# Expert weights fetched into two buffers by turns, and new duration constants behind the order of the streams

**Profile.** The page is one execution under the profiler, slowest core; times in us unless marked ns, Lnnn a source line. Parts: engine busy times, 40 slices in busy tenths (PEclk is TensorE's granted clock), DMA queues, the critical chain, the costliest instruction groups (busy, mean ns, idle before and its releaser), DMA issues.

```text
span 4084.5 us, 52440 instructions
## 1 busy us (share of the span) xinstructions
PE 3203.6 (78%) x18352; PEld 1922.3 (47%) x18352; DVE 2573.7 (63%) x6180; ACT 2265.7 (55%) x4874; POOL 1491.6 (37%) x1308
## 2 busy tenths in 40 slices
PE   3666877888778988888998777877787777788876
PEld 1244545655444554444554333554555555444433
DVE  3887874464578777667676998787444443455543
ACT  2444543443455666566666655666566666565553
POOL 2554454333344553124454555454112121111110
PEclk9878988989889999899998888888788888787775
DMA  5122123212110011110100011233233232331120
GB/s 193 42 79 80 52 64 94 66 46 66 54 34 1 1 28 34 44 42 13 45 1 13 22 38 45 91 105 102 73 93 106 86 112 75 84 89 29 35 50 6
DMA packets 193600, 238.26 MB, mean 58 GB/s; under 512 B 36984, under 2 KB 154168, under 8 KB 191288
## 3 DMA queue, kind: packets, MB, share of 16 engines
q1 hardware_dynamic: 169016, 157.43, 13.7%
q0 software_dynamic: 24320, 77.47, 6.3%
HBM read 183.61 MB, written 53.74 MB: 58 GB/s over the span
## 4 chain that ended last, share of the span: by engine, by line
PE 38%; DVE 13%; ACT 8%; DMA 5%; issue 4%; POOL 2%; another core or an unknown queue 1%; SPq 1%; DVEq 0%; ACTq 0%; POOLq 0%
PE psum L306 33%; ACT scratch L334 5%; DVE scratch L345 4%; PE psum L310 4%; DMA scratch<-L_experts_rows_dram,scratch 3%; DVE scratch L365 2%; ACT L330 1%; DVE scratch L357 1%; DVE scratch L349 1%; SPq L424 1%; DVE scratch L361 1%; ACT L334 1%; DVE scratch L353 1%; POOL scratch L345 1%
## 5 line engine op out<-in xcount | busy, mean ns | idle before, releaser
L334 ACT ACTIVATE scratch<-psum 128x512 f32<-128x512 f32 (+7 forms) x1812 | 843.2, 494 | 986.2 <-PE psum L306 696.6
L306 PE MATMUL psum<-scratch 128*32 128x128 f32 (+16 forms) x8016 | 1030.5, 345 | 298.4 <-DMA scratch<-L_experts_rows_dram,scratch 102.1
L306 PEld LDWEIGHTS psum<-scratch 128*32 128x32 f32 (+10 forms) x8016 | 648.0, 157 | 683.2 <-issue 264.4
L345 POOL TENSOR_TENSOR scratch<-scratch 128x512 f32<-128x512 f32 (+3 forms) x536 | 695.2, 1312 | 739.0 <-PE psum L306 287.1
L334 ACT ACTIVATE scratch<-scratch 128x255 f32<-128x255 f32 (+10 forms) x1368 | 620.7, 480 | 545.7 <-DVE scratch L357 261.2
L306 PE MATMUL psum<-scratch,w_constants 128*128 128x512 f32 (+2 forms) x848 | 469.5, 650 | 20.5 <-ACT scratch L334 16.4
L310 PE MATMUL psum<-w_constants,scratch 128*128 128x128 f32 (+2 forms) x1880 | 349.5, 311 | 129.8 <-DVE scratch L345 37.9
L345 DVE TENSOR_TENSOR scratch<-scratch,psum 128x512 f32<-128x512 f32 (+2 forms) x532 | 310.1, 587 | 216.2 <-PE psum L306 164.3
L357 DVE TENSOR_TENSOR_SCAN scratch<-scratch 128x512 f32<-128x512 f32 x256 | 419.0, 1638 | 15.8 <-POOL scratch L345 13.8
L306 PE MATMUL psum<-scratch,w_early 128*128 128x512 f32 (+10 forms) x912 | 320.2, 495 | 96.1 <-DVE scratch L345 52.6
L365 DVE TENSOR_REDUCE scratch<-psum 128x2 f32<-128x512 f32 (+2 forms) x336 | 225.2, 677 | 247.2 <-PE psum L306 205.8
(11 more groups left out here) (104 smaller groups left out, 4139.6 us busy)
## 6 DMA issues: line engine op xcount, KB each, us to landing
scratch<-b_out SPq DMA_DIRECT2D x80, 384.0 KB
slots_out<-scratch SPq DMA_DIRECT2D x112, 128.0 KB
q_stack<-scratch SPq DMA_DIRECT2D x72, 192.0 KB, 2.4
scratch<-q_out SPq DMA_DIRECT2D x96, 96.0 KB
scratch<-slots_in SPq DMA_DIRECT2D x16, 512.0 KB
q_out<-scratch SPq DMA_DIRECT2D x40, 192.0 KB, 2.7
scratch<-slots_in SPq DMA_DIRECT2D x16, 448.0 KB
scratch<-q_stack SPq DMA_DIRECT2D x24, 288.0 KB
```

The costliest lines, as they stand in the source:

```text
L306: return self.engine.matmul(out, lhsT, rhs, start=start, stop=stop, **kw)
L334: return self.engine.activation(out, src, function, **kw)
L345: return self.engine.tensor_tensor(out, a, b, op)
```

**Starting point.**

- time, median of 3: 4081.19 us (4078.17 to 4081.31)
- profiled execution: time, span: 4085.82 us, 4084.5 us
- busy: PE, PEld, DVE, ACT, POOL: 78%, 47%, 63%, 55%, 37%
- granted TensorE clock: 0.861
- chain that ended last, by engine: PE 38%, DVE 13%, ACT 8%, DMA 5%, issue 4%, POOL 2%
- of it, the fetches of experts' weights: 3%
- Pool's 112 fetch instructions: 119.7 us busy, 1068 ns each

**Task.**

```python
# L0, twice: 8 experts, 128 -> 512 -> 128, the two best experts of a token
lang_probs = softmax(x @ lang_w.T + lang_b)
router_probs = softmax(x @ router_w.T + router_b + 0.1 * pair_sums(lang_probs))
top_p, top_i = top_k(router_probs, 2)
top_p = top_p / top_p.sum(-1)
h = gelu(einsum('bsd,edh->bseh', x, w1) + b1)
expert_out = einsum('bseh,ehd->bsed', h, w2) + b2
out = (top_p * take(expert_out, top_i)).sum(2)
# L2, twice: the token is scaled by its gate first
top_scores, sel = top_k(softmax(x @ gate_w.T), 2)
xr = x[token] * top_scores                       # sorted by expert
h = silu(xr @ w1[e]) * (xr @ w3[e])              # e: the row's expert
out[token] += h @ w2[e]
# the network (the other blocks are scans, linear attention, attention, slots)
x = x + scan(norm(x));   x = x + L0_ffn(norm(x)); x = x + titans(norm(x)); x = x + L0_ffn(norm(x))
...
x = x + scan(norm(x));   x = x + L2_ffn(norm(x)); x = x + attn(norm(x));   x = x + L2_ffn(norm(x))
...
```

**Patch.** The experts' fetched weights get two buffers, used by turns. The second one lies over the slots' input rows (`by_slot`) and the gather's target (`by_token`) in the stream's scratch, so one of the hidden buffers moves to the end of that region. Fetch 0 waits for its row numbers as before, fetch 1 for the transposes of the last blocks, and fetch k from 2 on for the product `down` of block 2k-3. The semaphores of the indirect transfers are named anew. The duration constants behind the scheduler's order are changed for ScalarE, VectorE, Pool, the issue of a DMA and the transfers.

```diff
--- before.py
+++ after.py
@@ -329,19 +329,19 @@
             if self.table == self.LN_EXP:
                 self.engine.add_instruction(mybir.InstLoadActFuncSet(
                     name=self.nc.get_next_instruction_name(), act_func_set_id=self.LN_EXP_TABLE))
-        self.free += 175 + 0.833 * cols(out) + 200 * ("accum_out" in kw)
+        self.free += 130 + 0.833 * cols(out) + 200 * ("accum_out" in kw)
         self.free += 90 * sum(k in kw and not isinstance(kw[k], float) for k in ("bias", "scale"))
         return self.engine.activation(out, src, function, **kw)
 
 
 class Vector(Engine):
-    fixed, per_col = 150, 1 / 0.96
+    fixed, per_col, both_in_sbuf = 115, 1 / 0.96, 1.5
 
     def spend(self, out, factor=1.0):
         self.free += self.fixed + factor * self.per_col * cols(out)
 
     def tensor_tensor(self, out, a, b, op):
-        self.spend(out, 1.6 if cols(out) >= BANK and a.space == b.space else 1.0)
+        self.spend(out, self.both_in_sbuf if cols(out) >= BANK and a.space == b.space else 1.0)
         return self.engine.tensor_tensor(out, a, b, op)
 
     def tensor_scalar(self, out, src, *args):
@@ -353,7 +353,7 @@
         return self.engine.scalar_tensor_tensor(out, *args)
 
     def tensor_tensor_scan(self, out, *args):
-        self.spend(out, 2.8)
+        self.spend(out, 2.7 if cols(out) >= BANK else 1.9)
         return self.engine.tensor_tensor_scan(out, *args)
 
     def tensor_copy(self, out, src):
@@ -388,18 +388,19 @@
 class Queues:
 
 
-    FIXED, PER_BYTE = 1500, {F32: 1 / 400, BF16: 1 / 150}
+    FIXED = 1100
     free = 0.0
 
     def take(self, now, moved):
-        size = int(np.prod(moved.shape)) * (2 if moved.dtype == BF16 else 4)
-        self.free = max(self.free, now) + size * self.PER_BYTE[moved.dtype]
+        row = moved.shape[-1] * (2 if moved.dtype == BF16 else 4)
+        size = int(np.prod(moved.shape[:-1])) * row
+        self.free = max(self.free, now) + size / (210 if row >= 1024 else 130)
         return self.free - now + self.FIXED
 
 
 class Pool(Vector):
-    fixed, per_col = 40, 2.0
-    INDIRECT = 1100
+    fixed, per_col, both_in_sbuf = 60, 2.05, 1.25
+    INDIRECT = 970
 
     def __init__(self, engine, queues):
         super().__init__(engine)
@@ -412,7 +413,7 @@
 
 
 class Sync(Engine):
-    ISSUE = 410
+    ISSUE = 450
 
     def __init__(self, engine, queues):
         super().__init__(engine)
@@ -1035,10 +1036,13 @@
         after = self.used
         self.used = mark
         self.by_token = self.take(2, TILES, P)
+        self.used = after - COLS
         self.h = [self.xn, self.take(COLS)]
+        self.used = mark
+        second = self.take(self.row_size)
         self.used = after
         self.turned = self.take(2 * E, P)
-        self.fetched = self.take(self.row_size)
+        self.fetched = [self.take(self.row_size), second]
         self.scores, self.gates, self.kept = self.take(TILES, E), self.take(TILES, E), self.take_bf16(TILES * E)
         self.kept = v2(self.kept, E)
         self.top, self.row = self.take(TILES, 8), self.take(TILES)
@@ -1050,12 +1054,12 @@
         self.weight_rows = self.take(self.MORE).bitcast(U32)
 
     def weights(self, block):
-        return self.w["rows"][:, block * self.row_size:(block + 1) * self.row_size] if block < self.E else self.fetched
+        return self.w["rows"][:, block * self.row_size:(block + 1) * self.row_size] if block < self.E else self.fetched[block % 2]
 
     def in_place(self, i):
 
         x = self.ORDER[i]
-        return self.loaded() if x < self.E else self["fetched", 0, x - self.E]
+        return self.loaded() if x < self.E else self["indirect", (x - self.E) % 2, "weights", x - self.E]
 
     def pe_route(self, e, n):
         E, w = self.E, self.w
@@ -1170,15 +1174,12 @@
         for i in range(2):
             for t in range(TILES):
                 j = i * TILES + t
-                e.indirect_dma_start(self.s.slots_in, bass.IndirectOffsetOnAxis(self.at[:, j:j + 1], 0), src(i, t), None).then_inc(*self.post_dma("slots", 0, "x", i, t))
+                e.indirect_dma_start(self.s.slots_in, bass.IndirectOffsetOnAxis(self.at[:, j:j + 1], 0), src(i, t), None).then_inc(*self.post_dma("indirect", 1, "x", i, t))
 
     def pool_fetch(self, e):
         for k in range(self.MORE):
-            if k == 0:
-                e.wait_ge(*(yield self["router", "weight_rows"]))
-            else:
-                e.wait_ge(*(yield self["down", 2 * k - 1]))
-            e.indirect_dma_start(self.fetched, None, self.rows, bass.IndirectOffsetOnAxis(self.weight_rows[:, k:k + 1], 0)).then_inc(*self.post_dma("fetched", 0, k))
+            e.wait_ge(*(yield (self["router", "weight_rows"], self["turn", "blocks", 3])[k] if k < 2 else self["down", 2 * k - 3]))
+            e.indirect_dma_start(self.fetched[k % 2], None, self.rows, bass.IndirectOffsetOnAxis(self.weight_rows[:, k:k + 1], 0)).then_inc(*self.post_dma("indirect", k % 2, "weights", k))
 
     def pool_to_tokens(self, e):
         e.wait_ge(*(yield self["written", 1, "o", 3, self.E]))
@@ -1187,10 +1188,10 @@
         for i in range(2):
             for t in range(TILES):
                 j = i * TILES + t
-                e.indirect_dma_start(self.by_token[:, i, t, :], None, self.s.slots_out, bass.IndirectOffsetOnAxis(self.at[:, j:j + 1], 0)).then_inc(*self.post_dma("slots", 0, "o", i, t))
+                e.indirect_dma_start(self.by_token[:, i, t, :], None, self.s.slots_out, bass.IndirectOffsetOnAxis(self.at[:, j:j + 1], 0)).then_inc(*self.post_dma("indirect", 1, "o", i, t))
 
     def sp(self, e):
-        e.wait_ge(*(yield self["slots", 0, "x", 1, TILES - 1]))
+        e.wait_ge(*(yield self["indirect", 1, "x", 1, TILES - 1]))
         for half in range(2):
             x = range(8 * half, min(8 * half + 8, self.BLOCKS))
             src = self.s.slots_in.rearrange("(x p) c -> p x c", p=P)
@@ -1313,7 +1314,7 @@
                 e.wait_ge(*(yield self["down", i - 2]))
             e.tensor_tensor(h, v2(self.a, P), over(b1.unsqueeze(2), [P, self.hidden, P]), ALU.add).then_inc(*self.post("biased", i))
         y = self.by_token
-        e.wait_ge(*(yield self["slots", 0, "o", 1, TILES - 1]))
+        e.wait_ge(*(yield self["indirect", 1, "o", 1, TILES - 1]))
         e.wait_ge(*(yield self["router", "pair_gate"]))
         for t in range(TILES):
             last = e.tensor_scalar(y[:, 0, t, :], y[:, 0, t, :], self.pair_gate[:, 0, t:t + 1], None, ALU.mult)
```

**Effect.** Run time went down by 1.5%.

The kernel after takes 4014.31 us (median of four runs, 4006.03 to 4019.75) against 4079.68 us before (median of four): a ratio of 0.9845, 95% interval 0.9815 to 0.9876. Its profiled execution took 4019.71 us with a span of 4018.0 us, 66.5 us shorter than the span before.

The account below looks back on a forecast made before the run. The prediction took TensorE, shared by four streams, to set the pace where the change acts, partly waiting for weight fetches. 4081 minus 68 us of fetch waits, with 0 for the constants and the clock, gave 4013 us, range 3955 to 4062.

Parts of the forecast that it names:

- The main cause: Over the span, TensorE stands 102.1 us in 49 waits ended by fetches, issued late because of the one buffer.
- The size: Two thirds of TensorE's 102.1 us of fetch waits gained, about 68 us; the rest becomes waits for DVE and ACT.
- the price of the refitted constants: In all layers, they change only the order of instructions on each engine; priced at 0, some 25 us either way.
- The bound from above: The page's chain gives fetches 3% of the span, about 120 us, as the most that can be gained.
- The clock: TensorE's clock, 0.82 in the expert stretch, may rise a little if its gaps close; nothing added for it.
- The way to a slower time: Over the span, the new order makes DVE, ACT and Pool waits grow about 90 us, giving 4100 us; slower: chance 0.10.

**Why the time came out as predicted, and where the reasons fell short.**

**The main cause is as named: TensorE's waits for fetched weights.** The prediction said that TensorE stood 102.1 us waiting for fetched weights, since the only buffer let a fetch start just before its weights were needed, and that two buffers take these waits away. In the kernel after they are 3.9 us. With every engine's order held as it was before and only these waits taken away (the products read resident weights) the kernel took 3998.17 us against 4084.91 us: they were worth 86.7 us. A second buffer without the earlier issue did nothing that shows: 3996 us against 4000 us for the same order with one buffer.

**But the earlier fetch is not the only cure.** The refitted constants alone, with one buffer and late fetches, took the kernel to 4000 us, and in a second order, got by nudging one latency of the scheduler by 2 ns, to 3988 us. With both buffers and the earlier fetches added to them it took 4014 us, and nudged 4025 us. So the gain of the change can't be put down to the buffers: either half alone gained at least as much.

**The size was right in sum.** The prediction took 68 us, two thirds of the waits, as gained, and let the rest turn into waits for other engines. The span fell by 66.5 us: 98.2 us of fetch waits and 5.4 us of TensorE's busy time went, and 36.2 us came back as other waits. The predicted 4013 us met 4014.31 us.

**The step that failed is the price of the refitted constants, "0 with some 25 us either way".** Put alone into the kernel before, they gained 82 us, and in the nudged order 111 us, each against the kernel before measured beside it (ratios 0.978 and 0.973). The prediction had taken it that only an earlier fetch could remove the fetch waits; the constants left 37.7 and 35.5 us of them. The likely reason is that the order before reckoned a fetch too short, so that TensorE's in-order list held the products of fetched blocks too early. Counted from the start of Pool's instruction it reckoned 3.9 us where a trace has 4.0 us at the least and 4.4 us in the median; the refitted constants reckon 4.6 us. With that one reckoning alone made longer by 2.7 us and one buffer, the fetch waits fell from 102.1 to 17.8 us and the time from 4082 to 4029 us. Whether the missing 0.5 us made the waits, or the other constants took them away, was not separated. Nor do the constants touch the order alone: ScalarE loads its tables 412 times with them and 389 times before.

**The two halves gain the same waits, so they don't add.** Buffers and earlier fetches with the old constants took 3969 us, and nudged 3887 us; with the refitted constants on top 4014 us, and nudged 4025 us. With fetches early there is hardly a fetch wait left for the constants to take (1.0 and 9.2 us), and in both orders the constants cost: 45 and 138 us. Of the first, 32.1 us are other waits of TensorE (770.2 to 802.3 us) and 17.9 us its busy time (3180.3 to 3198.2 us, mean clock 0.865 to 0.855), which by the profiled spans makes 50 of 52 us. So the close hit is luck in part, two errors against each other: the earlier fetches gained more than 68 us, and the constants beside them were not free. Which of the refitted constants costs this, and whether it would in other orders, wasn't tried and stays open.

**The bound from above.** The prediction took about 120 us, the fetches' 3% of the chain that ended last, as the most that could be gained. The buffers and earlier fetches alone gained 114 us, and nudged 198 us (177 us against the kernel before with the same nudge). Each of these kernels has an order of its own, so a chain of the kernel before does not bound them.

**The clock, for which nothing was added.** It did not help the kernel after (0.855 for 0.861). With the order held and the fetch waits gone it rose to 0.870, and the same matmuls took 40.9 us less, so the waits' price holds a part that the list of waits doesn't show.

**The way to a slower time** was a new order whose waits for VectorE, ScalarE and Pool grow by a fifth, about 90 us, and eat the gain. By the rows of the kernel before they are 644.8 us, so a fifth would be 129 us. They grew by 62.4 us in the change, while waits for other transfers and gaps without a releaser fell by 26.2 us: the mechanism was there, at two thirds of the 90 us.

**What to carry to other kernels.**

When a list of in-order instructions is made by a build-time scheduler, look at a wait twice: it may be a resource (a buffer that comes free late) or an estimate that is too short, and removing either gains the same time only once. Compare changes of such a kernel in at least two orders each: a nudge of 2 ns in one constant moved one of these four kernels by 82 us and another by some 20 us (the other two by 11 and 12 us, within the scatter of their runs), so a single pair of times prices a change to some tens of us at best. To price a wait by itself, hold the order and take away what it waits for.

**What the runs showed of the hardware that had not been expected.**

The mean granted clock of TensorE, which moves between its levels of 1.2 and 2.4 GHz, rose when gaps were taken away: with the same matmuls in the same order, taking away 102.1 us of waits raised it from 0.861 to 0.870 (0.865 to 0.870 in the four runs of that kernel, 0.852 to 0.863 in the runs of the kernel before that went beside the experiments) and cut the busy time by 40.9 us, while other waits rose by 48.6 us. It is no rule of the sum of waits: in the kernel after, all waits fell by 62.0 us and the clock went from 0.861 to 0.855. It also differs between runs of one kernel, and the time with it: the kernel before with the refitted constants took 4009.56 us at 0.862 and 3982.71 us at 0.871.

An indirect fetch of about 0.5 MB landed 4.0 us after the start of Pool's instruction at the least, in each of the three traces that have the landing (of 28 to 32 of the 112 fetches); the medians were 4.4 to 4.7 us and the longest 7.5 to 9.7 us. The Trainium skill, "DMA: Bandwidth & Descriptors", section "Anatomy of one DMA — SWDGE (gpsimd) path", fits a DMA issued by gpsimd as about 2.0 us plus its bytes at 436 bytes per ns; for 526,336 bytes that makes an estimate of 3.2 us. The trace's 4.0 us and more is longer, with some 0.97 us of Pool's own instruction in it, and the measurement decides.
